# Weights and constants of the last two stages are prepared in the expert stage, and the places are stored at its tile 20

### What does this kernel compute?

```python
def _L0_ffn_ref(x, w_router, w1, w2, w3):              # 8 experts, hidden size 352, best 2
    scores = softmax(xf @ w_router.T)
    expert_weights, expert_indices = top_k(scores, 2)
    h = silu(einsum('td,edh->eth', xf, w1)) * einsum('td,edh->eth', xf, w3)
    y = einsum('eth,ehd->etd', h, w2)
    return sum(expert_weights * (the two chosen y))

def _L1_xattn_ref(q, k, v, qln_g, ..., Wq, Wk, Wv, Wg, bg, Wo):   # 16 heads of 16, context of 120 rows
    qn = _layernorm(q, qln_g, qln_b)
    q_ = qn @ Wq.T; kk = _layernorm(k, ...) @ Wk.T; vv = _layernorm(v, ...) @ Wv.T
    y = softmax(qh @ kh.T / sqrt(16)) @ vh             # for each head
    g = sigmoid(qn @ Wg.T + bg)
    return y * g @ Wo.T

def _L1_ffn_ref(x, w1, conv_w, conv_b, w2):            # hidden size 1024
    weight_quant = lambda w: clip(round(w / mean(abs(w))), -1, 1) * mean(abs(w))
    h = bit_linear(x, w1)                              # activations to 8 bits, weights by weight_quant
    h = silu(depthwise_conv1d(h, conv_w, conv_b))
    return bit_linear(h, w2)

x = x + tanh(g_xattn[0]) * _L0_xattn_ref(_layernorm(x), ctx, ...)
x = x + tanh(g_ffn[0])   * _L0_ffn_ref(_layernorm(x), ...)
x = x + tanh(g_xattn[1]) * _L1_xattn_ref(_layernorm(x), ctx, ctx, ...)
x = x + tanh(g_ffn[1])   * _L1_ffn_ref(_layernorm(x), ...)
```

### Which lines change?

A new class `Early` holds, for the rest of the kernel, the tiles that the last two stages need ready, most of them in one arena of 8192 floats a partition that the first attention uses for its probabilities and tables. The expert stage issues 13 loads of weights and constants, one after the store of each of tiles 1 to 13; the two 1 MB matrices and the two of 512 KB land in the staging buffers of the experts' weights. After the instructions of certain tiles, one or two preparing operations are put in on VectorE, ScalarE, GpSimd and TensorE. The store of the places is issued after that of tile 20. The heads of the last two blocks lose these loads, operations and waits.

```diff
+class Early:
+
+
+    def __init__(self, nc, ctx, sem):
+        def sb(name, shape, dt=F32):
+            return ctx.enter_context(nc.sbuf_tensor("p_" + name, shape, dt))
+
+        self.ident = sb("ident", [P, P])
+        self.tg = sb("tg", [P, 4])
+        self.identb = sb("identb", [P, P], BF16)
+        self.pairmask = sb("pairmask", [P, 2])
+        self.affine = sb("affine", [P, 4 * KC])
+        self.half_bg = sb("half_bg", [P, KC])
+        self.half_tg = sb("half_tg", [P, 1])
+        self.arena = sb("arena", [P, 8192])
+        part = lambda at, size: self.arena[:, at:at + size]
+        half = lambda at, size, k: part(at, size).bitcast(BF16).rearrange("p (k n) -> p k n", k=k)
+        self.wo = part(0, 512).rearrange("p (k n) -> p k n", k=KC)
+        self.wqh, self.wql, self.wkvh, self.wkvl = [half(512 + 512 * i, 512, KC) for i in range(4)]
+        self.k2 = part(2560, 1920).bitcast(BF16).rearrange("p (t h s) -> p t h s", t=2, h=H)
+        self.v1 = part(4480, 1024).rearrange("p (t h d) -> p t h d", t=2, h=H)
+        self.w_q = [half(5504, 1024, KC), half(6528, 1024, 8)]
+        self.ones = sb("ones", [P, P])
+        self.wsum, self.wmean, self.wscale = [sb(n, [P, 2]) for n in ("wsum", "wmean", "wscale")]
+        self.taps = sb("taps", [P, 8, 3])
+        self.cbias = sb("cbias", [P, 8])
+        self.factor = sb("factor", [P, 1])
...
-        ident = sb("ident", [P, P], F32)
-        identb = sb("identb", [P, P], BF16)
-        affine = sb("affine", [P, 4 * KC], F32)
-        half_bg = sb("half_bg", [P, KC], F32)
+        ident, identb, affine, half_bg, half_tg, pairmask = pre.ident, pre.identb, pre.affine, pre.half_bg, pre.half_tg, pre.pairmask
+        wo, k2, v1 = pre.wo, pre.k2, pre.v1
+        wqh, wql, wkvh, wkvl = pre.wqh, pre.wql, pre.wkvh, pre.wkvl
...
-        consts = [(ident[:, :], a["ident"]), (pairmask[:, :], a["pairmask"]), (onehot[96:128, :], a["onehot"]), (tg[:, :], a["gates"])]
-        consts += [(affine[:, :], a["affine"]), (half_bg[:, :], a["bgT"])]
-        N_CONST = 16 * len(consts)
-        N_LOW = 8
-        N_SET = 5
-        weights = [("wq1", wq), ("wkv1", wkv), ("wo1", wo)]
+        N_LOW = 6
...
         @block.sync
         def _(sp):
-            for name, w in weights[0:1]:
-                sp.dma_start(w[:, :, :].rearrange("p k n -> p (k n)"), a[name]).then_inc(s_w, 16)
-            for to, what in consts:
-                sp.dma_start(to, what).then_inc(s_const, 16)
-            for name, w in weights[1:]:
-                sp.dma_start(w[:, :, :].rearrange("p k n -> p (k n)"), a[name]).then_inc(s_w, 16)
...
-            nc.gpsimd.memset(v1[:, :, :, :], 0.0).then_inc(s_low, 1)
-            gp.wait_ge(s_low, N_LOW - 1)
-            nc.gpsimd.memset(v1[:, :, :, HD:HD + 1], 1.0).then_inc(s_low, 1)
...
-            act.wait_ge(s_const, N_CONST)
-            nc.scalar.activation(identb[:, :], ident[:, :], ACT.Copy).then_inc(s_set, 1)
-            for par in range(2):
-                nc.scalar.activation(k2[96:128, par, :, :].rearrange("p h s -> p (h s)"), onehot[96:128, :], ACT.Copy).then_inc(s_set, 1)
-            nc.scalar.activation(tg[:, :], tg[:, :], ACT.Tanh).then_inc(s_set, 1)
-            nc.scalar.activation(half_bg[:, :], half_bg[:, :], ACT.Copy, scale=0.5).then_inc(s_set, 1)
-            act.wait_ge(s_set, N_SET)
...
-            dve.wait_ge(s_const, N_CONST)
-            dve.wait_ge(s_set, N_SET)
             dve.wait_ge(s_low, N_LOW)
-            nc.vector.tensor_scalar(half_tg[:, :], tg[:, 2:3], 0.5, None, ALU.mult).then_inc(s_fold, 1)
-            dve.wait_ge(s_fold, 1)
-            dve.wait_ge(s_w, 48)
-            nc.vector.tensor_copy(wqh[:, :, :], wq[:, :, :]).then_inc(s_fold, 1)
-            dve.wait_ge(s_fold, 2)
-            nc.vector.tensor_tensor(wql[:, :, :], wq[:, :, :], wqh[:, :, :], ALU.subtract).then_inc(s_fold, 1)
-            nc.vector.tensor_copy(wkvh[:, :, :], wkv[:, :, :]).then_inc(s_fold, 1)
-            dve.wait_ge(s_fold, 4)
-            nc.vector.tensor_tensor(wkvl[:, :, :], wkv[:, :, :], wkvh[:, :, :], ALU.subtract).then_inc(s_fold, 1)
...
-            pe.wait_ge(s_w, 48)
-            pe.wait_ge(s_const, N_CONST)
-            pe.wait_ge(s_set, N_SET)
             pe.wait_ge(s_low, N_LOW)
...
-            pe.wait_ge(s_fold, 5)
...
+        onehot = sb("onehot", [P, H * S], F32)
+        w_f = [sh.w_f[i][:, 0:8 * D] for i in range(2)]
+        wkv = sh.w_f[0][:, 8 * D:12 * D].rearrange("p (k n) -> p k n", k=KC)
+        wq = sh.w_f[1][:, 8 * D:12 * D].rearrange("p (k n) -> p k n", k=KC)
+        early = [(w_f[0], a["fw1"]), (w_f[1], a["fw2"]), (sh.w_f[0][:, 8 * D:12 * D], a["wkv1"]), (sh.w_f[1][:, 8 * D:12 * D], a["wq1"]),
+                 (pre.wo[:, :, :].rearrange("p k n -> p (k n)"), a["wo1"]), (pre.ident[:, :], a["ident"]), (pre.tg[:, :], a["gates"]),
+                 (pre.pairmask[:, :], a["pairmask"]), (onehot[96:128, :], a["onehot"]), (pre.affine[:, :], a["affine"]), (pre.half_bg[:, :], a["bgT"]),
+                 (pre.taps[:, :, :].rearrange("p j k -> p (j k)"), a["taps"]), (pre.cbias[:, :], a["cbias"])]
+        ps_w = psum("ps_w", [P, 512])
...
                 store(b)
                 if b.n + 4 < TILES:
                     load(tiles[b.n + 4])
+                if b.n == 0:
+                    sp.wait_ge(sh.s_low, 6)
+                if 0 <= b.n - 1 < len(early):
+                    to, what = early[b.n - 1]
+                    sp.dma_start(to, what).then_inc(pre.s_ld, 16)
+                if b.n == 20:
+                    s_tab.wait(sp, once, "places")
+                    sp.dma_start(places.rearrange("b p k -> p b k"), placed[:, :, :, :].rearrange("p b t k -> p b (t k)")).then_inc(s_place, 16)
             for p in range(2):
                 sp.wait_ge(o_st[p], 16 * len(tiles[p::2]))
-            s_tab.wait(sp, once, "places")
-            sp.dma_start(places.rearrange("b p k -> p b k"), placed[:, :, :, :].rearrange("p b t k -> p b (t k)")).then_inc(s_place, 16)
             sp.wait_ge(s_place, 16)
...
+                if b.n == 2:
+                    nc.gpsimd.memset(pre.ones[:, :], 1.0).then_inc(pre.s_low, 1)
+                if b.n in (4, 6):
+                    nc.gpsimd.memset(pre.v1[:, (b.n - 4) // 2, :, :], 0.0).then_inc(pre.s_low, 1)
+                if b.n == 8:
+                    gp.wait_ge(pre.s_low, 3)
+                    nc.gpsimd.memset(pre.v1[:, :, :, HD:HD + 1], 1.0).then_inc(pre.s_low, 1)
...
+                if b.n == 16:
+                    act.wait_ge(pre.s_ld, 16 * len(early))
+                    nc.scalar.activation(pre.identb[:, :], pre.ident[:, :], ACT.Copy).then_inc(pre.s_set, 1)
+                    nc.scalar.activation(pre.half_bg[:, :], pre.half_bg[:, :], ACT.Copy, scale=0.5).then_inc(pre.s_set, 1)
+                if b.n in (18, 20):
+                    nc.scalar.activation(pre.k2[96:128, (b.n - 18) // 2, :, :].rearrange("p h s -> p (h s)"), onehot[96:128, :], ACT.Copy).then_inc(pre.s_set, 1)
+                if b.n == 40:
+                    nc.scalar.activation(pre.tg[:, :], pre.tg[:, :], ACT.Tanh).then_inc(pre.s_set, 1)
...
+            def prepare(n):
+                wv = pre.s_wv
+                if n == 18:
+                    nc.vector.tensor_copy(pre.wqh[:, :, :], wq).then_inc(wv, 1)
+                if n == 19:
+                    dve.wait_ge(wv, 1)
+                    nc.vector.tensor_tensor(pre.wql[:, :, :], wq, pre.wqh[:, :, :], ALU.subtract).then_inc(wv, 1)
+                if n == 20:
+                    nc.vector.tensor_copy(pre.wkvh[:, :, :], wkv).then_inc(wv, 1)
+                if n == 21:
+                    dve.wait_ge(wv, 3)
+                    nc.vector.tensor_tensor(pre.wkvl[:, :, :], wkv, pre.wkvh[:, :, :], ALU.subtract).then_inc(wv, 1)
+                if n in (22, 23):
+                    i = n - 22
+                    nc.vector.tensor_reduce(pre.wsum[:, i:i + 1], w_f[i], AX_X, ALU.add, apply_absolute_value=True).then_inc(wv, 1)
+                if n == 26:
+                    dve.wait_ge(wv, 7)
+                    nc.vector.tensor_scalar(pre.wmean[:, :], ps_w[:, 0:2], 1.0 / (1024 * D), 1e-5, ALU.mult, ALU.max).then_inc(wv, 1)
+                if n == 27:
+                    dve.wait_ge(wv, 8)
+                    nc.vector.reciprocal(pre.wscale[:, :], pre.wmean[:, :]).then_inc(wv, 1)
+                if n in (28, 31):
+                    i = (n - 28) // 3
+                    dve.wait_ge(wv, 9)
+                    nc.vector.tensor_scalar(w_f[i], w_f[i], pre.wscale[:, i:i + 1], ROUND, ALU.mult, ALU.add).then_inc(wv, 1)
+                if n in (29, 32):
+                    dve.wait_ge(wv, n - 19)
+                    i = (n - 29) // 3
+                    nc.vector.tensor_scalar(w_f[i], w_f[i], ROUND, 1.0, ALU.subtract, ALU.min).then_inc(wv, 1)
+                if n in (30, 33):
+                    dve.wait_ge(wv, n - 19)
+                    i = (n - 30) // 3
```

(134 more changed lines are left out.)

### What did one profiled run look like?

The page is one execution under the profiler, slowest core; times in us unless marked ns, Lnnn a source line. Parts: engine busy times, 40 slices in busy tenths (PEclk is TensorE's granted clock), DMA queues, the critical chain, the costliest instruction groups (busy, mean ns, idle before and its releaser), DMA issues. The chain is left out here.

```text
span 2106.8 us, 52285 instructions
## 1 busy us (share of the span) xinstructions
PE 1781.5 (85%) x16125; PEld 1471.3 (70%) x16125; DVE 1466.6 (70%) x4237; ACT 1433.2 (68%) x2754; POOL 1016.3 (48%) x1358
## 2 busy tenths in 40 slices
PE   4878999999827999999982899999999368778876
PEld 3656777777626999999971678787877256666665
DVE  4887888888524233233322789898888489999995
ACT  5887888888613444444331677777777189999997
POOL 3355767767541222222225777777773033343332
PEclk8899999999958999999995999999999689999999
DMA  4414333333223223222225445454542211221121
GB/s 159 160 47 160 100 108 119 101 101 112 78 69 102 84 89 89 84 89 89 84 74 96 96 108 123 103 124 105 122 107 65 77 41 61 63 71 60 60 64 47
DMA packets 190845, 194.23 MB, mean 92 GB/s; under 512 B 33344, under 2 KB 180416, under 8 KB 189696
## 3 DMA queue, kind: packets, MB, share of 16 engines
q1 hardware_dynamic: 166144, 157.94, 24.8%
q0 software_dynamic: 24576, 34.62, 8.1%
HBM read 118.20 MB, written 74.30 MB: 91 GB/s over the span
## 5 line engine op out<-in xcount | busy, mean ns | idle before, releaser
L1904 POOL TENSOR_TENSOR e_h_lo<-e_h 128x256 bf16<-128x256 f32 (+1 forms) x213 | 130.1, 611 | 340.7 <-DVE e_h L2003 340.7
L2003 DVE TENSOR_TENSOR e_h<-e_s,e_ps_ab 128x256 f32<-128x256 f32 (+1 forms) x213 | 89.4, 420 | 290.4 <-ACT e_s L1920 290.4
L2020 PE MATMUL e_ps_ab<-e_xt_hi,k_w_hi 128*128 128x256 bf16 (+1 forms) x852 | 233.5, 274 | 0.1
L2020 PE MATMUL e_ps_ab<-e_xt_hi,k_w_lo 128*128 128x256 bf16 (+1 forms) x852 | 233.3, 274 | 0.0
L2020 PE MATMUL e_ps_ab<-e_xt_lo,k_w_hi 128*128 128x256 bf16 (+1 forms) x852 | 233.3, 274 | 0.0
L1920 ACT ACTIVATE e_s<-e_ps_ab 128x256 f32<-128x256 f32 (+1 forms) x213 | 81.3, 382 | 152.5 <-PE e_ps_ab L2020 152.5
L1927 ACT ACTIVATE e_yo<-e_ps_y,e_xe 128x256 f32<-128x256 f32 x142 | 59.5, 470 | 112.7 <-PE e_ps_y L2020 112.7
L2476 PE MATMUL f_ps_h<-f_qh,f_w_q 128*128 128x256 bf16 x512 | 119.4, 276 | 10.6 <-DVE f_y L2378 3.1
L2209 POOL TENSOR_TENSOR f_y<-f_y,f_tmp 128x510 f32<-128x510 f32 x32 | 40.5, 1267 | 180.8 <-DVE f_y L2351 180.8
L2476 PE MATMUL f_ps_h<-f_ql,f_w_q 128*128 128x256 bf16 x512 | 119.4, 276 | 0.0
L2020 PE MATMUL e_ps_y<-e_w_hi,e_h 128*128 (+1 forms) x426 | 116.5, 273 | 0.0
(11 more groups left out here) (441 smaller groups left out, 6743.2 us busy)
## 6 DMA issues: line engine op xcount, KB each, us to landing
e_xe<-sent_rows SPq DMA_DIRECT2D x71, 272.0 KB, 2.8
back_rows<-e_yo SPq DMA_DIRECT2D x71, 256.0 KB, 2.1
x_rows<-a_x SPq DMA_DIRECT2D x64, 256.0 KB
a_xa<-in_x SPq DMA_DIRECT2D x32, 256.0 KB, 4.6
a_xt<-in_xT SPq DMA_DIRECT2D x32, 256.0 KB
a_xr<-in_x SPq DMA_DIRECT2D x32, 256.0 KB
a_xa<-x_rows SPq DMA_DIRECT2D x32, 256.0 KB, 3.1
x_rows<-a_xa SPq DMA_DIRECT2D x32, 256.0 KB
```

What stands on the lines that cost most here:

```text
L1904: nc.gpsimd.tensor_tensor(h_lo[0:k, b.par, c, :], h[0:k, b.par, c, :], h_hi[0:k, b.par, c, :], ALU.subtract).then_inc(mg.sem, 1)
L2003: nc.vector.tensor_tensor(h[0:k, b.par, c, :], s[0:k, c, :], ps_ab[0:k, c, N:2 * N], ALU.mult).then_inc(mh.sem, 1)
L2020: last = nc.tensor.matmul(to, left, right, start=(i == 0), stop=(i == len(terms) - 1))
```

### What were the times without the change?

| what | value |
|---|---|
| time, median of 3 runs (lowest to highest) | 2098.6 us (2096.36 to 2099.64) |
| profiled execution: time, span in the trace | 2108.64 us, 2106.8 us |
| busy in the span: PE, DVE, ACT, POOL | 1781.5, 1466.6, 1433.2, 1016.3 us |
| experts, 570 to 1090 us: PE, DVE, ACT, POOL busy of 520 | 466.60, 166.87, 195.81, 159.08 us |
| experts, 570 to 1090 us: DMA share, GB/s | 0.28, 86 |
| experts, DVE's idle time ahead of a tile's first hidden piece, at 1080.27 us | 2.87 us |
| end of experts, 1100 to 1110 us: PE busy, DMA share, GB/s | 0.00 us, 0.73, 33 |
| second attention, first row statistics on DVE | 1137.08 us |
| second attention, PE's wait ahead of its first transpose | 41.9 us |
| second attention, POOL's wait for the first rows of x | 7.9 us |
| second attention, weight halves on DVE; one copy of the one-hot rows on ACT | 0.70 + 1.22 + 0.69 + 1.23 us; 1.79 us |
| feed-forward, waits of PE ahead of its first two products | 17.3 and 16.2 us |
| clock granted to PE, 1660 to 1690 us | 0.50 |

### Did it help?

New time over old: 0.9843, so faster.

The changed kernel takes 2066.69 us (median of 8 runs, 2060.71 to 2073.95) where the kernel before took 2099.25 us beside it: a ratio of 0.9843, with a 95% interval from 0.9825 to 0.9861, or 29 to 37 us less. The profiled execution took 2063.36 us, with a span of 2061.5 us.

What follows compares the result with a forecast made beforehand. TensorE was taken to pace the expert tiles and to stand still behind serial chains at the last two stages' heads. 2098.6 − 18 (second attention) − 19 (feed-forward) + 2 (given back) = 2064 us, range 2055 to 2074.

Steps and rivals of the forecast that it cites:

- The store of the places holds the block's end, 11.5 us: Head of second attention: places store issued at 1102.10 us delays next block's first load to 1114.09; block would start 11.5 us earlier.
- x no longer queues behind nine loads, nor shares the DMA engines with them: 6 to 8 us: Head of second attention: first load of x gains about 4.2 us in the queue, 2 to 4 us more in landing.
- The feed-forward's weight work stands in series, 19 us: Head of feed-forward: with x loaded first, row statistics begin near 1659.5 us instead of 1678.91, saving about 19 us.
- Given back among the experts, 2 us: Expert tiles: inserted VectorE and ScalarE work, over 2 MB of loads and the 12 us store may stall TensorE, 2 us.

### Why was the prediction right?

The main cause: two serial heads, at which TensorE stood still, were shortened from 36.8 to 18.6 us (second attention) and from 24.9 to 5.5 us (feed-forward), and only 1.7 us came back in the expert stage. A head is counted from the last store of the stage ahead to the first row statistics, VectorE's first operation on the stage's data. TensorE's waits fell with it: from 41.9 to 23.7 us ahead of its first transpose in the second attention, and from 17.3 + 16.2 us to 14.5 us at the start of the feed-forward. The heads and the 1.7 us make 36 us by the traces; the time fell by 33 us (ratio 0.9843, 0.9825 to 0.9861), from 2099 to 2067 us, where 2064 us had been predicted.

- *The store of the places holds the block's end, 11.5 us.* Right: from the last expert store to the next block's first load it took 13.8 us before and 2.2 us after, 11.6 us less. With this store alone put back at the end, the next block's first load waited 10.7 us behind it, the head grew from 18.6 to 29.3 us, and the kernel took 2073.83 us in place of 2066.69. The store moves only 64 KB, but in 4096 pieces of 16 bytes, and landed 11.3 us after its issue at the end of the block before and 12.3 us after it at tile 20, while a tile's store of 256 KB had a median landing of 2.1 us before. The Trainium skill says, in "DMA: Bandwidth & Descriptors", under "Why small descriptors are slow (HBM only)", that every packet and descriptor carries a fixed overhead; this trace agrees in so far as the 64 KB in small pieces took 12.3 us, but no run here shows how much of that is this overhead.
- *x no longer queues behind nine loads, nor shares the DMA engines with them: 6 to 8 us.* Right in kind, and 6.6 us in size: 4.2 us for the queue, 1.7 us for the landing of x (1123.20 − 1118.73 = 4.5 us before, 2.8 us after), 0.7 us in the gathers of the experts' rows. For the landing 2 to 4 us had been estimated, from GpSimd's wait of 7.9 us for x and a median landing of 3.1 us; but 3.45 us of that wait lay before x was issued, so that only 1.7 us came of it. With the second attention's preparation put back at its head, that head was 8 us longer, while VectorE was done with the weights 10 us ahead of the gathered rows: the work taken from VectorE and ScalarE was worth nothing there, only the loads ahead of x were. What is left of this head is mostly the gathers: 13.2 of its 18.6 us lie between the landing of x and the first row statistics.
- *The feed-forward's weight work stands in series, 19 us.* Right: 19.4 us in the trace. With that preparation alone put back, the head was 25.0 us long and the kernel took 2082.7 us, 16 us more. Here VectorE's 13.4 us did count, because the first sequence's statistics wait on the same engine behind them; the other 6 us are the wait for the weights' loads, less the landing of x.
- *Given back among the experts, 2 us.* Right in size (1.7 us), but the 2 us had been taken without a sum, so that this was luck, and of the causes that were named (VectorE's and ScalarE's operations, the loads, the store of the places) only the last is seen to act. The inserted operations cost nothing: but for one tile, the stores of the tiles in the changed kernel stay 6.34 us apart, as before (6.48 us at most), even around the 1.8 us copies on ScalarE and VectorE's longest inserted operation of 2.3 us. What cost was the store of the places, ahead of one tile load in the queue.

The timeline of SyncE's DMA queue of the changed kernel shows that one tile:

```profile
778.57 0.37 SPq L1866 DMA_DIRECT2D back_rows<-e_yo  x1
779.68 0.38 SPq L1862 DMA_DIRECT2D e_xe<-sent_rows  x1
780.11 0.47 SPq L1885 DMA_DIRECT2D places<-e_placed  x1
784.90 0.37 SPq L1866 DMA_DIRECT2D back_rows<-e_yo  x1
786.01 0.38 SPq L1862 DMA_DIRECT2D e_xe<-sent_rows  x1
791.25 0.36 SPq L1866 DMA_DIRECT2D back_rows<-e_yo  x1
...
799.68 0.36 SPq L1866 DMA_DIRECT2D back_rows<-e_yo  x1
```

The next row is that of TensorE, in its own timeline:

```profile
793.53 0.66 PE L2078 MATMUL e_ps_t<-k_ident,e_xe 128*128 128x128 f32 x4 [1.88 <-DMA e_xe<-sent_rows]
```

The load issued at 786.01 us, while the small pieces were still on their way, was seen landed at 793.53 us, 7.5 us later, and TensorE waited 1.88 us for it; the stores of that tile lie 8.43 us apart in place of 6.34. With the store still at tile 20, but the feed-forward's or the second attention's preparation put back at its head, the same one tile took 7.14 and 8.11 us; with the places stored at the end no tile took more than 6.48 us. The Trainium skill says in "DMA: Bandwidth & Descriptors", under "Queues, rings and completion order", that descriptors on a DMA engine are consumed in ring order; the trace agrees in kind, since the load behind the small pieces took 7.5 us where such loads had a median of 2.8 us before, and landed 1.1 us after the small pieces (780.11 + 12.3 = 792.4 us). How much of the delay is the order in the queue and how much the sharing of the DMA engines with the pieces, no run here separates.

ScalarE's timeline of the changed kernel shows why a copy inserted there cost nothing:

```profile
759.54 1.80 ACT L1943 ACTIVATE p_arena<-e_onehot 32x1920 bf16<-32x1920 f32 x1
761.37 0.38 ACT L1919 ACTIVATE e_s<-e_ps_ab 128x256 f32<-128x256 f32 x1
761.65 0.59 ACT L1914 ACTIVATE e_xt_hi<-e_ps_t 128x512 bf16<-128x512 f32 x1
762.13 0.39 ACT L1919 ACTIVATE e_s<-e_ps_ab 128x256 f32<-128x256 f32 x1
763.05 0.38 ACT L1919 ACTIVATE e_s<-e_ps_ab 96x256 f32<-96x256 f32 x1 [0.53 <-PE e_ps_ab L2071]
```

The rows after the copy follow without idle time until ScalarE has caught up, by the third piece of the tile, where it waits for TensorE again.

Open: the three parts, each put back alone (the store of the places, the feed-forward's preparation, the second attention's preparation), cost 7.1 + 16.0 + 2.4 = 25.5 us by the medians, 29 us if the ratios are used (0.33, 0.86 and 0.19 per cent of 2100 us), against 33 us in all. The intervals are about 4 us wide to either side, and the new layout of the first attention's tables and probabilities, which alone gave a ratio of 0.9991 (0.998 to 1.0002), may hold 0 to 4 us of it.

### What carries over to other kernels?

At a stage's head (the stretch in which it waits for its first data), price what stands between the last store of the stage ahead and the first operation on the first data, and look for idle time behind each piece of it: preparation that ends 10 us before the data arrive is free where it is, while preparation on the engine that works on the data first, loads queued ahead of the data, and a store that the block waits for lengthened the head here by their full length (13.4, 4.2 and 11.6 us). In the time somewhat less was seen of it: 7 us by the medians for the store, and 16 us for the feed-forward's preparation, whose head was 19.6 us longer. Such work fitted into a stage bound by another engine, in pieces of at most 2.3 us in a tile of 6.34 us, of which VectorE had been busy for about a third and ScalarE for somewhat more (166.87 and 195.81 of 520 us). A slow DMA of small pieces is moved with an eye on what is issued behind it in the same queue.

### What was not expected of the hardware?

A store of 64 KB in 16-byte pieces took 12.3 us to land in the middle of the experts, a stretch in which the DMA engines had been busy for 0.28 of the time before, and hardly less, 11.3 us, at the end of the experts before, where nothing followed it in its queue until it had landed. And four buffers for the tiles gave little slack: the tile load was issued at 786.01 us and wanted at 793.53 − 1.88 = 791.65 us, 5.6 us later, because it waits for the results of the tile whose buffer it reuses; with a usual landing of 2.8 us (the median before) that leaves less than 3 us for anything ahead of it in the queue.
